# Feed-forward of a hybrid block: the bias product as one stacked float32r pass, and a wait of its own for each PSUM bank of the first projection

### What is the reference?

```python
def ffn(x):                                    # x is layernormed; D = F = 128
    hs = x @ sw1 + sb1                         # one shared expert, 2F wide
    shared = swiglu(hs) @ sw2 + sb2
    probs = softmax(x @ gate_w + gate_b)       # 8 routed experts
    topk_probs, topk_idx = top_k(probs, 2)
    cw = sum(one_hot(topk_idx, 8) * topk_probs[..., None], axis=-2)
    for e in range(8):                         # all experts are computed densely
        out_e[e] = swiglu(x @ rw1[e] + rb1[e]) @ rw2[e] + rb2[e]
    return shared + einsum('ebsd,bse->bsd', out_e, cw)
# swiglu(h): a, b = split(h); silu(a) * b
```

### What was edited?

The bias product was one float32 matmul of the 9 bias rows with the 9 transposed gate weights. It becomes one float32r matmul over 73 partitions, which hold three blocks of nine rows: high bias x high weight, low bias x high weight, high bias x low weight. For this the gate chain gets three more VectorE steps (20 steps before, 23 after; the order in which `group` hands them out stays), the gate transpose writes 104 partitions where it wrote 9, and ScalarE makes two copies of it. In `hidden` the first bank waits for Silu to have read it, and the second for the weighing; before, both waited for the weighing. The two runs of the feed-forward share one set of semaphores, where each had its own (group numbers go on from `g0 = k * NG`).

```diff
-        GN = 19
+        GN = 22
...
-        cwT = sb("cwT", [NX, G4, P])
+        cwr = sb("cwr", [P, G4, NE], f32r)
+        cwT = sb("cwT", [R_CW + NE, GT])
+        cw3 = sb("cw3", [2 * R_LO + NX, GT], f32r)
...
+            pool.tensor_copy(b2r[:], b2f[:]).then_inc(s["su_w"], 1)
+            pool.wait_ge(s["su_w"], 1)
+            lo = slice(R_LO, R_LO + NX)
+            pool.tensor_tensor(b2r[lo], b2f[lo], fp(b2r[lo]), ALU.subtract).then_inc(s["su_w"], 1)
...
                 def gate_t(g):            # ScalarE
-                    act.wait_ge(s["f_ct%d" % k], g + 1)
+                    act.wait_ge(s["f_ct"], g + 1)
...
-                    act.activation(cwT[:], PS[0:NX, 5, :].rearrange("e (t p) -> e t p", t=G4),
-                                   ACT.Copy).then_inc(s["f_ctc%d" % k], 1)
+                    act.activation(cwT[R_CW:R_CW + NE], PS[R_CW:R_CW + NE, 5, :], ACT.Copy).then_inc(s["f_ctc"], 1)
+                    act.activation(cw3[:], PS[0:2 * R_LO + NX, 5, :], ACT.Copy).then_inc(s["f_ctc"], 1)
...
                 def gate_t(g, par):       # TensorE
...
-                        m = pe.transpose(PS[0:NX, 5, t * P:(t + 1) * P], cwt[:, par, t, :], ident)
+                        m = pe.transpose(PS[0:R_CW + NE, 5, t * P:(t + 1) * P], cwt[:, par, t, :], ident)
...
                 def hidden(g, p, par):
...
-                    reached(pe, s["f_w%d" % k], g * NX + p - 1)
...
                     for j in range(2):
+                        reached(pe, s["f_w" if j else "f_s"], g * NX + p - 1)
...
-                        pe.matmul(PS[:, 4, :], b2[:], cwT[:].rearrange("e t p -> e (t p)"), start=True, stop=False)
+                        pe.matmul(PS[:, 4, :], b2r[:], cw3[:], start=True, stop=False)
...
                 def gate(g, par, n, upto_n):   # VectorE
...
-                            m = dve.tensor_tensor(cwt[:, par, :, 0:NE], lg[11], each(g1[:, 5, :]), ALU.mult)
-                        m.then_inc(s["f_lg%d" % k] if n < GN else s["f_cw%d" % k], 1)
+                        elif n == 19:
+                            m = dve.tensor_tensor(cwt[:, par, :, R_CW:R_CW + NE], lg[11], each(g1[:, 5, :]), ALU.mult)
+                        elif n == 20:
+                            m = dve.tensor_copy(cwr[:], cwt[:, par, :, R_CW:R_CW + NE])
+                        elif n == 21:
+                            high = cwt[:, par, :, 0:2 * R_LO].rearrange("p t (r e) -> p t r e", r=2)[:, :, :, 0:NE]
+                            m = dve.tensor_copy(high, fp(cwr[:]).unsqueeze(2).broadcast_to([P, G4, 2, NE]))
+                        else:
+                            m = dve.tensor_tensor(cwt[:, par, :, 2 * R_LO:2 * R_LO + NE], cwt[:, par, :, R_CW:R_CW + NE],
+                                                  fp(cwr[:]), ALU.subtract)
+                        m.then_inc(s["f_lg"] if n < GN else s["f_cw"], 1)
```

More of the change, by code:

```diff
@@ L3 @@
 from contextlib import ExitStack
-N_W = 15
+N_W = 19
 N_TPC = 8
-N_DVE = 11
+N_DVE = 14
 SPN = 15
@@ L74, in hybrid_block_kernel @@
         cb = b1n[:, 2 * NX + 2:]
-        b2 = sb("b2", [NX, D])
+        R_LO, R_CW = 32, 96
+        b2f = sb("b2f", [2 * R_LO + NX, D])
+        b2r = sb("b2r", [2 * R_LO + NX, D], f32r)
         gws = sb("gws", [P, NE])
@@ L217, in hybrid_block_kernel @@
             m_rr m_yt m_ytc m_o m_st m_h m_x m_h0 m_cn0 o_done""".split()
+        names += """f_bn f_ag f_ve f_rs f_nm f_xn f_tr f_xh f_xf f_xl f_gl f_lg f_th f_cw f_ct f_ctc
+            f_h f_s f_g f_w f_hi f_lo f_o f_yc f_yb f_x f_wr""".split()
         for k in (0, 1):
-            names += [n + str(k) for n in """f_bn f_ag f_ve f_rs f_nm f_xn f_tr f_xh f_xf f_xl f_gl f_lg f_th f_cw f_ct
-                f_ctc f_h f_s f_g f_w f_hi f_lo f_o f_yc f_yb f_x f_wr""".split()]
             names += ["f_c%s%d" % (n, k) for n in "abcd"]
@@ L267, in shares_to_all @@
             def shares_to_all(k, g, par):
-                sp_.wait_ge(s["f_ctc%d" % k], g + 1)
+                g = g + k * NG
+                sp_.wait_ge(s["f_ctc"], 2 * g + 1)
                 for j in range(NE // CH):
[L271 to L274, removed]
+                    reached(sp_, broadcast_in(par, j * CH), 16 * (g // 2))
+                reached(sp_, s["f_w"], (g - 1) * NX)
+                sp_.dma_start(cw_dram[par], cwT[R_CW:R_CW + NE]).then_inc(s["f_wr"], 16)
+                sp_.wait_ge(s["f_wr"], 16 * (g + 1))
                 for j in range(NE // CH):
@@ L297, in _ @@
         def _(pool):
+            pool.memset(b2f[:], 0.0).then_inc(s["su_dve"], 1)
             pool.memset(ones[:], 1.0).then_inc(s["su_dve"], 1)
@@ L301, in _ @@
                 pool.memset(rank[:, :, e:e + 1], float(NE - e)).then_inc(s["su_dve"], 1)
-            pool.memset(cwt[:], 1.0).then_inc(s["su_dve"], 1)
+            pool.memset(cwt[:], 0.0).then_inc(s["su_dve"], 1)
+            pool.wait_ge(s["su_dve"], N_DVE - 2)
+            pool.memset(cwt[:, :, :, NE:NX], 1.0).then_inc(s["su_dve"], 1)
+            pool.memset(cwt[:, :, :, R_LO + NE:R_LO + NX], 1.0).then_inc(s["su_dve"], 1)
             pool.wait_ge(s["su_dve"], N_DVE)
@@ L336, in experts @@
             def experts(k):
+                g0 = k * NG
                 def power(g):
-                    pool.wait_ge(s["f_ve%d" % k], g + 1)
-                    pool.tensor_tensor(frs[:], fve[:], half[:, 0:G4], ALU.pow).then_inc(s["f_rs%d" % k], 1)
+                    pool.wait_ge(s["f_ve"], g + 1)
+                    pool.tensor_tensor(frs[:], fve[:], half[:, 0:G4], ALU.pow).then_inc(s["f_rs"], 1)
                 def rows_lo(g, par):
[L342 to L345, removed]
+                    pool.wait_ge(s["f_xf"], g + 1)
+                    pool.wait_ge(s["f_xh"], g + 1)
+                    reached(pool, s["f_h"], (g - 1) * NX)
+                    pool.tensor_tensor(fxl[:, par, :], fxf, fp(fxh[:, par, :]), ALU.subtract).then_inc(s["f_xl"], 1)
                 def low(g, p, par):
@@ L364, in group @@
                             rows_lo(g + 2, par)
[L366 to L372, removed]
+                power(g0 + 0)
+                rows_lo(g0 + 0, 0)
+                power(g0 + 1)
+                rows_lo(g0 + 1, 1)
+                low(g0 + 0, -1, 0)
+                group(g0 + 0, 0, 2)
+                group(g0 + 1, 1, 2)
                 with pool.Fori(1, NG // 2 - 1) as i:
[L374 to L377, removed]
+                    group(g0 + 2 * i, 0, 2)
+                    group(g0 + 2 * i + 1, 1, 2)
+                group(g0 + NG - 2, 0, 1)
+                group(g0 + NG - 1, 1, 0)
             experts(0)
@@ L462, in _ @@
             act.dma_start(cols[0:2 * NE], rb1.rearrange("e (k f) -> (e k) f", f=F)).then_inc(s["ld_w"], 16)
-            act.dma_start(b2[0:NE, :], rb2).then_inc(s["ld_w"], 16)
-            act.dma_start(b2[NE:NX, :], sb2).then_inc(s["ld_w"], 16)
+            act.wait_ge(s["su_dve"], 1)
+            for n in (0, R_LO, 2 * R_LO):
+                act.dma_start(b2f[n:n + NE, :], rb2).then_inc(s["ld_w"], 16)
+                act.dma_start(b2f[n + NE:n + NX, :], sb2).then_inc(s["ld_w"], 16)
             act.dma_start(gws[:], gate_w).then_inc(s["ld_w"], 16)
@@ L523, in experts @@
             def experts(k):
+                g0 = k * NG
                 def rows(g):
-                    act.wait_ge(s["f_nm%d" % k], g + 1)
-                    reached(act, s["f_tr%d" % k], g)
+                    act.wait_ge(s["f_nm"], g + 1)
+                    reached(act, s["f_tr"], g)
                     for t in range(G4):
-                        act.activation(fxn[:, t, :], X[:, g * G4 + t, :], ACT.Identity, bias=fnm[:, t:t + 1],
-                                       scale=frs[:, t:t + 1]).then_inc(s["f_xn%d" % k], 1)
+                        act.activation(fxn[:, t, :], X[:, (g - k * NG) * G4 + t, :], ACT.Identity, bias=fnm[:, t:t + 1],
+                                       scale=frs[:, t:t + 1]).then_inc(s["f_xn"], 1)
@@ L531, in rows_t @@
                 def rows_t(g):
[L532 to L535, removed]
+                    act.wait_ge(s["f_tr"], g + 1)
+                    reached(act, s["f_gl"], g)
+                    reached(act, s["f_xl"], g)
+                    act.activation(fxf, PS[:, 6, :], ACT.Copy).then_inc(s["f_xf"], 1)
@@ L554, in silu @@
                     i = g * NX + p
-                    act.wait_ge(s["f_h%d" % k], i + 1)
+                    act.wait_ge(s["f_h"], i + 1)
                     if p == 2:
-                        act.wait_ge(s["f_w%d" % k], i - 1)
+                        act.wait_ge(s["f_w"], i - 1)
                     else:
-                        reached(act, s["f_g%d" % k], g * NE + p - 2 if p > 2 else (g - 1) * NE + p + NX - 2)
+                        reached(act, s["f_g"], g * NE + p - 2 if p > 2 else (g - 1) * NE + p + NX - 2)
                     act.activation(sil[:, o, :], PS[:, 2 * o, :], ACT.Silu,
-                                   bias=b1[:, ORD[p], 0:1]).then_inc(s["f_s%d" % k], 1)
```

(161 more changed lines are left out.)

57 lines of the change are left out of this document (26 added, 31 removed).

### Where does the old version spend its time?

The page is one execution under the profiler, slowest core; times in us unless marked ns, Lnnn a source line. Parts: engine busy times, 40 slices in busy tenths (PEclk is TensorE's granted clock), DMA queues, the critical chain, the costliest instruction groups (busy, mean ns, idle before and its releaser), DMA issues.

```text
span 1710.8 us, 30213 instructions
## 1 busy us (share of the span) xinstructions
PE 1512.2 (88%) x8252; PEld 1236.8 (72%) x8252; DVE 1274.4 (74%) x3565; ACT 988.4 (58%) x1813; POOL 844.3 (49%) x796
## 2 busy tenths in 40 slices
PE   4999999889999999969887888788877999999998
PEld 3888888857777777747676777677666677777776
DVE  4677767567777777668889888888885677777775
ACT  2555555456666666655556655665563566666665
POOL 0301010035555555536656666676673465555554
PEclk9999999979999999968889989998997899999999
DMA  5000000021223212200000000000000233322232
GB/s 159 1 1 0 0 0 0 1 99 61 89 99 99 85 64 98 100 1 1 1 1 1 1 0 1 1 1 1 0 1 12 96 106 111 111 84 89 105 111 68
DMA packets 40407, 79.49 MB, mean 46 GB/s; under 512 B 3937, under 2 KB 23558, under 8 KB 40326
## 3 DMA queue, kind: packets, MB, share of 16 engines
q1 hardware_dynamic: 36284, 76.30, 12.9%
q10 hardware_dynamic: 4042, 2.33, 0.5%
HBM read 73.89 MB, written 4.72 MB: 46 GB/s over the span
## 4 chain that ended last, share of the span: by engine, by line
PE 52%; DVE 21%; issue 13%; ACT 10%; DVEq 2%; DMA 1%; ACTq 1%; POOL 1%; SPq 0%; POOLq 0%
PE PS L249 11%; PE PS L251 10%; PE PS L250 10%; PE PS L780 6%; DVE AF L1495 3%; PE PS L792 3%; ACT AF L560 2%; DVE AF L1340 2%; PE PS L1031 2%; PE PS L1030 2%; DVE PS L1325 2%; ACT AF L528 2%; DVE fst L1245 1%; PE PS L827 1%; DVE fnm L1258 1%
## 5 line engine op out<-in xcount | busy, mean ns | idle before, releaser
L353 POOL TENSOR_TENSOR kl<-AF,kh 128x512 fp32r<-128x512 f32 x288 | 370.6, 1287 | 324.2 <-ACT kh L569 303.2
L1325 DVE SCALAR_TENSOR_TENSOR PS<-PS,b1n,AF 128x512 f32<-128x512 f32 x256 | 194.1, 758 | 140.7 <-ACT AF L560 138.9
L560 ACT ACTIVATE AF<-PS,b1n 128x512 f32<-128x512 f32 x288 | 196.8, 683 | 134.0 <-PE PS L251 130.5
L249 PE MATMUL PS<-AR,w1h 128*128 128x512 f32 x576 | 235.9, 410 | 34.6 <-DVE AF L1340 34.3
L569 ACT ACTIVATE kh<-AF 128x512 fp32r<-128x512 f32 x288 | 181.4, 630 | 87.6 <-PE PS L251 80.3
L251 PE MATMUL PS<-AR,w1l 128*128 128x512 f32 x576 | 229.4, 398 | 0.0
L250 PE MATMUL PS<-AR,w1h 128*128 128x512 f32 x576 | 228.1, 396 | 0.0
L1340 DVE TENSOR_TENSOR AF<-PS,AF 128x512 f32<-128x512 f32 x256 | 177.1, 692 | 14.3 <-DMA AF<-cw_rows 2.6
L1495 DVE SCALAR_TENSOR_TENSOR AF<-AF,cw 128x512 f32<-128x512 f32 x192 | 171.3, 892 | 15.7 <-ACT AF L642 13.8
L249 PEld LDWEIGHTS PS<-AR,w1h 128*128 128x128 f32 x576 | 109.8, 191 | 83.3 <-DVE AF L1340 59.9
L249 PE MATMUL PS<-kh,w2h 128*128 128x512 f32 x288 | 125.3, 435 | 3.5 <-POOL kl L353 3.3
(11 more groups left out here) (246 smaller groups left out, 3655.1 us busy)
## 6 DMA issues: line engine op xcount, KB each, us to landing
AF<-cw_rows SPq DMA_DIRECT2D x128, 512.0 KB, 5.4
X<-in_L_attn_a_Q_dram SPq DMA_DIRECT2D x8, 512.0 KB, 3.7
out_dram<-X SPq DMA_DIRECT2D x16, 256.0 KB, 2.3
AF<-in_L_ffn_rw_dram ACTq DMA_DIRECT2D x1, 1024.0 KB
AF<-in_L_ffn_rw_dram ACTq DMA_DIRECT2D x1, 512.0 KB
cw_rows<-cwT SPq DMA_DIRECT2D x32, 16.0 KB
AF<-in_L_attn_b_W_in_dram ACTq DMA_DIRECT2D x1, 384.0 KB
mk<-in_masks_dram SPq DMA_DIRECT2D x1, 256.0 KB, 3.3
```

Source lines behind the costliest of these rows:

```text
L249: pe.matmul(dst, ah, bh, start=start, stop=False)
L353: pool.tensor_tensor(gl[:, o, :], gw[:, p % 3, :], fp(gh[:, o, :]), ALU.subtract).then_inc(s["f_lo%d" % k], 1)
L560: act.activation(sil[:, o, :], PS[:, 2 * o, :], ACT.Silu, bias=b1[:, ORD[p], 0:1]).then_inc(s["f_s%d" % k], 1)
L1325: m = dve.scalar_tensor_tensor(gw[:, 0, :] if p == 0 else h, h, b1[:, ORD[p], 1:2], sil[:, o, :], ALU.add, ALU.mult)
```

### How long did it take before?

| | before |
|---|---|
| median of 3 runs | 1706.52 us (1705.22 to 1709.84) |
| the profiled execution, its own time | 1713.05 us |
| its span | 1710.8 us |
| TensorE matmul busy | 1512.2 us (88%) |
| VectorE busy | 1274.4 us (74%) |
| ScalarE busy | 988.4 us (58%) |
| GpSimd busy | 844.3 us (49%) |
| mean granted TensorE clock | 0.947 |
| stretch 464 to 738 us (first feed-forward): TensorE busy, granted clock | 261.37 of 274.00 us, 1.00 |
| stretch 1335 to 1711 us (second feed-forward): TensorE busy, granted clock | 354.09 of 376.00 us, 0.99 |

### What was expected?

TensorE was taken to pace the feed-forward stages; to the kernel before, 40 us of waits at the gate transpose and about 2 us in prologues and the rest were added, giving 1748 us, range 1722 to 1766.

### Faster or slower?

New time over old: 1.0515, so slower.

| | before | after |
|---|---|---|
| median | 1707.72 us (4 runs, 1705.22 to 1709.84) | 1795.45 us (4 runs, 1793.56 to 1797.61) |
| ratio, 95% interval | | 1.0515 [1.0494, 1.0535] |
| the profiled execution's own time, its span | 1713.05, 1710.8 us | 1794.64, 1792.6 us |
| TensorE matmul busy | 1512.2 us | 1506.8 us |
| VectorE busy | 1274.4 us | 1306.3 us |

The kernel is 5.2% slower. A group period is counted from residual addition to residual addition (first to last one of a stage). The two stages grow by 42.2 + 43.7 = 85.9 us, nearly all of the loss of 87.7 us: 2.9 us a group. TensorE has no more work than before; it waits, and at times runs slower.

A forecast was written before the change was run, and what follows sets the result against it.

The forecast's parts named there:

- This step of the argument: Gate chain in the feed-forward: three more steps, two per place, push the last one behind the multiplication, delaying the gate transpose.
- The price of that wait: TensorE before the gate transpose: 1.4 us lost a group in 28 groups, 40 us.
- The last step: End of the gate chain on VectorE: 0.2 us long, ending near 591.85 us, behind the multiplication.
- The separate bank waits: First projection in the changed kernel: 0.7 us a group not won, as TensorE arrives after the weighing.
- The bank waits: Before the first projection: 34.3 us idle, the first bank's three matmuls could fill 0.7 us, at best 20 us in all.
- GpSimd's low part: Output product behind the bias product: needs this part, ending at 582.17, so a short pass gains near zero.
- the pacing engine: Both feed-forward stages: TensorE matmuls follow nearly without gaps, about 24 us per group of four row tiles.

### Why the direction was right and the size wrong

The forecast was 1748 us, 41 us slower; measured were 1795.45 us against 1707.72, 88 us slower, outside the range of 1722 to 1766 us.

**The main cause** is where one of the new steps lands. The change adds three steps to the gate chain on VectorE, and the kernel hands the chain out two steps at a time, so the last step falls behind the multiplication of the third slot. That multiplication waits for Silu, Silu for the normalised rows, and TensorE, which runs in order, stands before the gate transpose meanwhile: 4.40 us in one group, 125.4 us in all, where it had waited 1.1 us. With the same three steps handed out behind the negated mean (the small step that releases the rows) and ahead of the multiplication, and nothing else changed, the kernel took 1680.84 us (0.9818 of before, against 1.0515). This step of the argument was right, down to the place.

**The price of that wait was mis-sized.** The prediction let the last step end at 591.85 us (its sum comes to 591.83), let transposes and output product follow in 1.5 us, and so charged 1.4 us a group for 28 groups, 40 us. The stages grew by 85.9 us over 30 group periods, 2.9 us each. Three terms were missing or wrong:

- *The last step takes 1.20 us, not 0.2.* Its operands both lie in SBUF, and it does not finish before GpSimd's subtraction does (ends 594.67 and 594.63). With one operand taken from PSUM it took 181 ns, and the first stage 13.0 us less; with both in SBUF, but at a place where GpSimd is idle, it took 191 ns. The trace before had the sign of it: the negated mean, 128 x 4 elements, took 0.75 us and ended at 588.08, GpSimd's subtraction beside it at 588.06. The prediction took 0.2 us from a step that reads PSUM. The Trainium skill, "SBUF — State Buffer", section "SBUF: two separate sides", calls the read and write ports that VectorE and GpSimd share an exclusive lock, held for the whole instruction, for a VectorE operation with two SBUF inputs against a GpSimd operation that reads SBUF; the 1203 ns and 181 ns agree with it.
- *The clock falls behind the pause.* After 4.4 us of idling the granted clock was 0.51 (1.2 GHz) for the next 3 us, with transposes of 421 ns for 272; from the first of them (594.73) to the next projection (597.71) it took 2.98 us, where the prediction had 1.5. With 14 matmuls added into the pause, the wait itself left in place, the clock stayed at 1.00 and the kernel took 1760.47 us, 35 us less. The prediction kept TensorE at full clock. The Trainium skill, "TensorE: Matmul & The Clock Gate", section "What's actually happening", says that the clock is gated by how busy the engine has been, between 1.2 and 2.4 GHz; the granted clock agrees.
- *The separate bank waits still give something beside the pause.* The prediction counted them as nothing in the changed kernel; undoing them there cost 6.8 us in the first stage (393.9 against 387.1) and 14 us in all. Where exactly that comes from stays open.

Taken in the first stage, by 15 groups: 1.4 + 13.0/15 + 16.2/15 - 6.8/15 = 2.9 us a group, and 42.2/15 = 2.8 us were measured. The sum assumes that the terms do not act on each other, which the second stage contradicts: there, freeing the last step from the collision gave nothing, since the clock was lower (0.88 for 0.94). Nor was the 1.4 us measured alone. Read from the one group's times, the place loses 1.4 + 1.0 (the step) + 1.5 (behind the pause) = 3.9 us, and about 1 us a group is won back elsewhere: 6.8/15 = 0.45 us by the bank waits, the rest was not isolated. So the two experiments show that both terms are real, and the close agreement of 2.9 with 2.8 us is partly luck.

**The bank waits, in the kernel before, were judged rightly.** The prediction saw 34.3 us of idle time and 20 us at best to win. With this part alone the kernel took 1684.63 us, about 25 us less than before.

**The bias product: right that it gains little, for a wrong reason.** The prediction held that the output product behind it waits for GpSimd's low part, which ended at the same moment, 582.17. That low part belongs to the next slot: in the trace after, the output product starts at 583.13 while GpSimd works from 583.00 to 584.30. TensorE does save 0.9 us there: the product ahead of the bias and the one behind it start at 582.67 and 583.13, and before they started at

```profile
580.84 0.40 PE L251 MATMUL PS<-AR,w1l 128*128 128x512 f32 x1
...
582.22 0.51 PE L249 MATMUL PS<-kh,w2h 128*128 128x512 f32 x1
```

But the prediction took TensorE alone for the pacing engine, and in the stretch around the bias product it is not alone. With the bank waits alone VectorE is busy for 8.73 of 9.10 us there, and with both parts and the steps well placed for 8.72 of 9.00 us. In that last kernel TensorE's busy time was 9.7 us less than with the bank waits alone (314.86 against 324.52 us) and the stage as long (333.4 against 332.8 us).

### What carries over to other kernels?

When a chain of small operations is handed out between larger ones, count where its last step lands after each addition, and what the engine in front of it waits for at that place: here one step of 0.2 us behind the wrong operation cost 5% and more (a ratio of 1.0515, against 0.993 and 0.9818 with it elsewhere). Price a pause of TensorE with the half clock that may follow it (it did behind 3.38 and 4.40 us, and not behind about 1 us), and a VectorE operation on SBUF with GpSimd's operation beside it. And ask, before saving time on the pacing engine, whether a second engine is full in that stretch; the saving becomes a wait otherwise.

### What did the hardware show that was not expected?

- A cast of 128 x 32 elements from SBUF to SBUF, with one input, is held up beside GpSimd too: 0.74 us ending at 589.97, GpSimd at 589.93, and 0.17 us where GpSimd was idle. The negated mean right behind it then took 0.16 us in place of 0.75, so the two together took 0.96 us from the end of the weighing, where the negated mean alone had taken 0.67.
- A shorter pause is not always cheaper: with the last gate step at 181 ns the pause was about 0.9 us shorter, and the mean granted clock in the second stage was 0.88 where it had been 0.94, and the stage took 387.7 us against 387.5. The clock over the whole kernel was lower in all four executions (0.905 to 0.914, against 0.921 to 0.931).
- Pauses of 0.84 us (steps behind the negated mean) and of 1.07 us (kernel before) left the clock at 1.00, and so did two of 0.60 and 0.23 us with the added matmuls between them.
